# Token gathers and the power of the second norm, moved up in GpSimd's order

### What does this kernel compute?

```python
h = L0_tok_w[x]                                     # x (16, 128), w (50257, 128)
a = layernorm(h)                                    # (h - mean) / sqrt(var + 1e-5)
Q, K, V = a @ Wq.T, a @ Wk.T, a @ Wv.T              # 64, 64, 128 wide
dist = max(|Q|^2 + |K|^2 - 2 Q K^T, 0)
h = h + softmax(-dist / (2 lam^2)) @ V
f = layernorm(h)
leaf = tree_of_sigmoids(f @ rw.T + rb)              # 8 weights per token
y_e = gelu(f @ w1[e] + b1[e]) @ w2[e] + b2[e]       # 8 experts, 128 -> 512 -> 128
out = h + sum_e leaf[:, e] * y_e
```

### What was edited?

In GpSimd's order the gathers of the tokens of group n + 1 move from slots 12 to 14 to slots 10 to 12, and the power of the second norm of group n moves from slot 11 to slot 10, so that it stands in front of the sum `add(g, 4)`. The other engines' orders are as before.

```diff
-            gathers = {12: (0,), 13: (1, 2), 14: (3,)}
+            gathers = {10: (0, 1), 11: (2,), 12: (3,)}
 
             for g in range(G):
                 n = g + 1
                 for s in range(U):
-                    if n < G and s == 11:
+                    if n < G and s == 10:
                         inverse_deviation(1, whole(n))
                     if n + 1 < G and s == 15:
                         inverse_deviation(0, whole(n + 1))
                     if s % 2 == 0 and s > 2:
                         add(g, s // 2 - 1)
```

### Where does the old version spend its time?

One profiled execution on the slowest core, in us unless ns is written; L12 is line 12 of the kernel. 1 busy time (PEld: TensorE's weight loads), 2 busy tenths in 40 slices (PEclk: granted clock), 3 DMA queues, 4 the chain that ended last, 5 costly groups with the idle time before them and its releaser, 6 DMA issues.

```text
span 244.0 us, 3012 instructions
## 1 busy us (share of the span) xinstructions
PE 223.0 (91%) x1020; PEld 176.2 (72%) x1020; DVE 174.5 (72%) x315; ACT 170.0 (70%) x255; POOL 94.3 (39%) x74
## 2 busy tenths in 40 slices
PE   1987899999999869999999939999999999999993
PEld 0866777788688657888678828788868878888881
DVE  2668789998886595665587587567297586868684
ACT  2278889778687746779685725977868778776850
POOL 4767409468558450212057832022225320222222
PEclk9999999999999979999999977999999999999998
DMA  2399026000000019000000006500000007300001
GB/s 71 98 331 304 2 92 256 0 3 0 0 0 24 22 43 325 21 4 1 0 1 13 22 11 213 177 0 3 0 0 0 3 4 248 140 0 3 0 0 43
DMA packets 11261, 15.11 MB, mean 62 GB/s; under 512 B 1311, under 2 KB 7918, under 8 KB 11246
## 3 DMA queue, kind: packets, MB, share of 16 engines
q1 hardware_dynamic: 10558, 13.87, 17.4%
q0 software_dynamic: 512, 1.05, 1.6%
q10 hardware_dynamic: 176, 0.01, 0.0%
HBM read 13.81 MB, written 1.11 MB: 61 GB/s over the span
## 4 chain that ended last, share of the span: by engine, by line
PE 62%; DVE 16%; POOL 10%; DMA 5%; issue 3%; ACT 2%; POOLq 0%; ACTq 0%
PE hid L895 9%; PE hid L890 9%; PE hid L891 9%; PE y L930 9%; PE y L931 9%; PE y L935 8%; DVE g_lo L672 5%; DMA h<-in_L_tok_w_dram,ids_cols 4%; POOL acc L376 4%; POOL h L353 3%; POOL rstd_ffn L360 2%; DVE xn L591 1%; PE y L925 1%; PE pa L848 1%; PE pa L839 1%
## 5 line engine op out<-in xcount | busy, mean ns | idle before, releaser
L489 ACT ACTIVATE g_full<-hid,small_t 128x512 f32<-128x512 f32 x116 | 78.8, 688 | 36.2 <-PE hid L895 33.7
L672 DVE TENSOR_TENSOR g_lo<-g_full,g_hi 128x1024 fp32r<-128x1024 f32 x58 | 81.5, 1407 | 24.5 <-ACT g_hi L496 24.0
L376 POOL TENSOR_TENSOR acc<-acc,part 128x512 f32<-128x512 f32 x27 | 40.2, 1490 | 119.2 <-DVE part L682 119.2
L890 PE MATMUL hid<-x_hi,w_hi 128*128 128x512 f32 (+1 forms) x132 | 55.4, 421 | 0.9 <-ACT x_hi L469 0.9
L891 PE MATMUL hid<-x_hi,w_lo 128*128 128x512 f32 (+1 forms) x132 | 51.6, 392 | 0.0
L895 PE MATMUL hid<-x_lo,w_hi 128*128 128x512 f32 (+1 forms) x132 | 51.5, 394 | 0.0
L930 PE MATMUL y<-g_hi,w_hi 128*128 128x512 f32 x116 | 48.1, 414 | 0.2 <-DVE acc L682 0.2
L931 PE MATMUL y<-g_hi,w_lo 128*128 128x512 f32 x116 | 46.8, 403 | 0.0
L496 ACT ACTIVATE g_hi<-g_full 128x1024 fp32r<-128x1024 f32 x41 | 43.5, 1060 | 1.3
L935 PE MATMUL y<-g_lo,w_hi 128*128 128x512 f32 x116 | 37.0, 401 | 0.0
L890 PEld LDWEIGHTS hid<-x_hi,w_hi 128*128 128x128 f32 x132 | 25.1, 190 | 7.6 <-issue 2.1
(11 more groups left out here) (120 smaller groups left out, 208.0 us busy)
## 6 DMA issues: line engine op xcount, KB each, us to landing
leaf_bc<-leaf_scratch SPq DMA_DIRECT2D x16, 512.0 KB, 5.4
w_raw<-in_L_ffn_w_dram SPq DMA_DIRECT2D x16, 256.0 KB, 6.0
out_dram<-h SPq DMA_DIRECT2D x3, 256.0 KB, 5.6
h<-in_L_tok_w_dram,ids_cols POOLq DMA_INDIRECT x16, 3.3
out_dram<-h SPq DMA_DIRECT2D x2, 128.0 KB, 1.8
wv_rows<-in_L_attn_Wv_dram SPq DMA_DIRECT2D x1, 64.0 KB
leaf_scratch<-leaf_t SPq DMA_DIRECT2D x4, 16.0 KB, 1.4
wkq_rows<-in_L_attn_Wk_dram SPq DMA_DIRECT2D x1, 32.0 KB
```

The costliest lines, as they stand in the source:

```text
L376: nc.gpsimd.tensor_tensor(acc[:, :], acc[:, :], part[:, e % 2, :], ALU.add).then_inc(added, 1)
L489: last = nc.scalar.activation(to[:, t * N:(t + 1) * N], hid[u % 2][:, t * N:(t + 1) * N], ACT.Gelu, bias=b1_t(e, kp * UT + t))
L672: dve.tensor_tensor(g_lo[:, u % HS, :], g_full[:, u % 2, :], g_hi[:, u % HS, :].bitcast(f32), ALU.subtract).then_inc(g_lo_done, 1)
L890: mm(dst, w_hi, x_hi[:, toks], start=True, stop=False)
```

### How long did it take before?

| what | value |
|---|---|
| time, median of 3 runs | 247.4 us (243.7 to 248.19) |
| the profiled execution's own time | 245.78 us |
| its span | 244.0 us |
| TensorE matmul busy | 223.0 us, 91% |
| VectorE busy | 174.5 us, 72% |
| ScalarE busy | 170.0 us, 70% |
| GpSimd busy | 94.3 us, 39% |
| share of TensorE in the chain that ended last | 62% |
| share of VectorE / GpSimd / DMA in that chain | 16% / 10% / 5% |
| mean granted TensorE clock | 0.975 |

### Did it help?

Run time went down by 3.5%.

The changed kernel took 236.68 us (median of 4 runs, 236.39 to 236.85) against 247.63 us (4 runs, 243.7 to 248.19) of the kernel before: a ratio of 0.9652, 95% interval 0.9603 to 0.9702. In the profiled executions the span fell from 244.0 to 234.6 us, by 9.4 us. The ratios leave out runs more than 1.5% above the fastest of their kernel, so they are not always the quotient of the medians: the medians lie 10.95 us apart, and 3.5% of 247.63 us is 8.6 us.

What follows compares the result with a forecast made beforehand. TensorE was taken to bound the kernel, nearly without a gap except at group ends. Waits of 4.75 us plus 4.0 us of slow clock, 8.75 us, were to go from 247.4 us; forecast 239.2 us, range 235.5 to 244.0 us.

Steps and rivals of the forecast that it cites:

- The path: At the first two group ends, the last gather, issued one sum earlier, lands before VectorE asks; 4.75 us of waits go.
- The sum: Over the whole kernel, 4.75 us of waits and 4.0 us of slow clock go, 8.75 us in all.
- VectorE's waits of 2.35 and 2.40 us: At the moments ending the first two groups: these waits go, 4.75 us, and as much of TensorE's.
- 0.8 and 1.8 us of TensorE's waits: At the first two borders: what stays of TensorE's 3.12 and 4.19 us waits for the leaves.
- the slow stretches: Six microseconds behind each of two borders, clock at 0.72 and 0.62: gone if short gaps leave it high, 1.7 and 2.3 us.
- the power in front of the sum: In VectorE's normalizing: takes away a wait, but TensorE has no gap there, so nothing was counted.
- The strongest way to slower: Three gathers, 5.3 us, delay the sixth sum, mixing and TensorE by 3 us in two groups; clock falls; about 251 us, unlikely.
- The half gain: At the borders, the remaining waits still lower the clock: 247.4 - 4.75 = 242.6 us; held likelier than the slower case.

Runs made afterwards that it cites:

- the last two experiments: Against the kernel before: first gather alone moved to slot 11, 244.03 us, ratio 0.9972; gathers moved as in the change, power left in slot 11, 239.56 us, ratio 0.9827.

### Why was the prediction right, and where it missed?

The main cause of the gain of 3.5% is that the last of the four gathers of the next group but one lands before VectorE needs it. Before, GpSimd issued it at 80.08 us, behind the sum of the seventh expert; VectorE stood 2.35 and 2.40 us for it at the ends of the first two groups; TensorE stood 3.12 and 4.19 us for the router's leaves, which come behind the moments in VectorE's order; and the granted clock behind these two waits was 0.72 and 0.62. After, the gather is issued at 75.03 us, VectorE does not wait, TensorE waits 0.65 and 0.66 us, the clock is at 1.00, and the span fell from 244.0 to 234.6 us. With the gathers alone moved, and the power left behind the fifth sum, the kernel took 237.31 us, ratio 0.9682 (0.9616 to 0.9748); the full change has 0.9652 (0.9603 to 0.9702).

The steps of the prediction, one by one:

- The path: the last gather would land before VectorE asks, VectorE's wait would go at both borders, and TensorE's wait for the leaves and the slow clock behind it would go with it. It held at both borders; at the third there was none to lose.
- The sum: 247.4 - 8.75 is 238.65 us, and 239.2 us was forecast, 0.55 us more without a reason. Measured were 236.68 us.
- That VectorE's waits of 2.35 and 2.40 us go, and as much of TensorE's, 4.75 us: TensorE's waits fell by 6.0 us. This is the term that was mis-sized. The wait of 4.19 us held 1.1 us that was not the gather's: a subtraction of VectorE took 2.27 us beside GpSimd's sum, and 1.23 us in the changed kernel, where the sum is done earlier. At the first border, where the subtraction had already taken 1.25 us, the wait fell by 2.47 us, near the 2.35 us predicted.
- That 0.8 and 1.8 us of TensorE's waits would stay was so at the first border (0.65 us) and not at the second (0.66 us), for the same reason.
- That the slow stretches would go, 1.7 + 2.3 = 4.0 us: they went, and were worth 3.4 us, by what is left of the span (9.4 - 6.0) and by TensorE's busy time, 223.0 us before and 219.6 after for the same 1020 instructions. The first was sized too high: in two kernels where the clock fell behind the first border alone, TensorE's busy time was 1.0 and 1.2 us above the changed kernel's. That leaves some 2.3 us for the second. With TensorE kept busy by useless turns during the wait, and the leaves as late as before, the clock stayed at 1.00 and the kernel took 243.46 us, ratio 0.9919 (0.9882 to 0.9956). So the clock is a cost apart from the wait. What follows for the sum: 6.0 + 3.4 = 9.4 us, forecast 4.75 + 4.0 = 8.75 us. One term was 1.25 us too small and the other 0.6 us too large, so they made up for each other in part, and that was luck.
- That the power in front of the sum counts for nothing: true in this change, not true in general. With the gathers moved, it may stand in front of the fifth sum or behind it (234.6 and 234.8 us of span). Behind two gathers it costs 2.6 us, as TensorE waits 1.32 us for the turned norm in each of two groups (239.56 us, ratio 0.9827, 0.9709 to 0.9946). And moved alone, with the gathers late, it brings 1.0% (ratio 0.9901, 0.9864 to 0.9939): VectorE no longer waits 0.91 us for it, the sixth sum then starts ahead of VectorE's subtraction and takes 1.29 us for 2.21, the gathers end sooner, and the seventh sum no longer meets the next subtraction. That this collision is all of the 1.0% was not settled: another kernel that took it away, by one gather moved forward, had it gone from its trace, but its time (ratio 0.9972, 0.9925 to 1.0019) cannot be told from no change.
- The strongest way to slower, gathers in front of the sixth sum that hold up the mixing, did not come. In the changed kernel the sixth sum started at 73.25 us, for 72.62 before, and ended at 74.88, for 74.83; nobody waited for it. Its price was not added up from its own terms: 247.4 - 4.75 + 2 x 3 is 248.65 us, not 251.
- The half gain, 242.6 us with the clock still falling behind what is left of the waits, did not come either: behind 0.65 and 0.66 us of waiting the clock stayed at 1.00.

The clock needs a word more, as it goes with an unsteady time of the kernel before. In the profiled executions of all kernels TensorE stood idle for 3 us or more at seven of these borders; the clock fell behind four (3.04, 3.12, 3.16 and 4.19 us) and not behind three (3.07, 3.07 and 3.09 us). At the other borders, with 1.94 us or less of idle, it did not fall. Of the kernel before, one run beside the last two experiments took 242.6 us at a mean granted clock of 0.993 and another 245.3 us at 0.984; the four runs of the changed kernel, which has no such wait, lie within 0.5 us of each other.

Two sections of the Trainium skill bear on this. "TensorE: Matmul & The Clock Gate", Part 1, says that the clock is gated to half by how busy TensorE has lately been, which gives the levels of 1.2 and 2.4 GHz. The trace agrees: behind the 4.19 us wait, products of 512 columns follow each other at 0.43 us, and at 0.23 us once the clock is back; and with the wait filled by turns the clock stays up. The other is the Trainium skill's "SBUF — State Buffer", section "Who interferes with whom": a VectorE instruction with two inputs in SBUF contends with a GpSimd instruction that reads SBUF, the shared pair of ports is an exclusive lock, and the order of issue decides who blocks. The trace agrees here too: the sum that starts at 136.36 us takes its 1.31 us, and the subtraction that starts at 136.50 us takes 2.27 us for 1.23; where the subtraction starts first, at 129.22 us, it takes 1.22 us and the sum that starts at 129.38 us takes 2.21 for 1.29. One pair does not fit by its recorded starts: with the last gather alone moved, the subtraction started at 135.11 and took 2.51 us, and the sum at 135.21 and took 1.32.

### What carries over to other kernels?

Where an engine waits for a transfer, ask first what stands in front of its issue in the issuing engine's order: here a gather waited behind a sum that had to wait for a later product, and five microseconds of earlier issue cost nothing. When a step is pulled forward in a fixed order, pull forward with it what others wait for from the same engine; left behind two gathers, a power of 1 us cost 2.6 us. And price a wait of TensorE of 3 us and more with the clock behind it, about 1.1 and 2.3 us here, and look in the trace for instructions of VectorE and GpSimd that take double their usual time, since such a collision travels into the wait.

### What did the runs show of the hardware that was not expected?

- The clock was uncertain behind a wait of about 3.1 us: it fell behind waits of 3.04, 3.12 and 3.16 us, and stayed behind 3.07, 3.07 and 3.09 us.
- Turns of the identity at 0.11 us each, of no use to the result, held the clock through a wait of 4.2 us when 1.5 us or less of it were idle.
- The power of 128x4 elements took 1.04 us on GpSimd while VectorE did nothing, and 1.92 to 2.01 us while VectorE was subtracting.
- The same gather took between 0.94 and 1.98 us to issue. Four in a row, with the last gather alone moved, took from 75.17 to 81.97 us at the first border, 6.8 us, and from 130.35 to 135.20 us at the second, 4.85 us, in one run and in the same place of the order. The traces show what goes with it. Of the 64 gathers inside the groups in the eight kernels profiled, 27 were issued while a subtraction of VectorE (128x1024) had 0.66 us or more to go; they took 1.49 to 1.98 us, and each ended 0.81 to 0.90 us behind that subtraction. The other 37 took 0.94 to 1.39 us. No experiment moved a subtraction alone, so this is read from the traces and not tested.
